# Reordered tile loop: layer-norm statistics between the convolution sums, transposes ahead of their own convolution, and input loads issued after the band transfer

### What is the reference?

```python
x = x + ln(s4conv(ln(x)))             # x: (1, 8192, 4096)
x = x + ln(ffn(ln(x)))
# s4conv: y = causal convolution of each row (length 4096) with K, + D * u;  K = S4 kernel
#         from Lambda, p, q, B, Ct, step (64 states)
# ffn:    x @ kernel(4096x4096) + bias + (x @ A_eff.T) @ B_eff.T + (x @ A_s.T) @ B_s.T
#         A_eff, B_eff: the gated sum of 16 LoRA matrices of rank 32
```

### Which lines change?

- Loads: tile 2 of the input, the fourth block of LoRA A and the four blocks `lb0` of LoRA B are issued after the band transfer has landed, not ahead of it.
- VectorE: the eight statistics pieces of tile i+1 stand between the eight `ya` sums of tile i; its aggregate follows them and its finish comes ahead of the sum that makes x1. The statistics of tile i+2 at the end of iteration i, and those of tile 1 ahead of the loop, are gone.
- TensorE: the transposes of tile i stand in its own convolution, two groups ahead of the chunk that needs them; ScalarE evicts them in the same order.
- GpSimd: `norm2(i-1)` comes ahead of `norm1(i+1)`, in one loop with the first weight blocks.
- The LoRA product in iteration i is that of tile i-2, not i-1; the gated selection matrices `ghl` are built after the prologue's squarings, `ln1_finish(0)` one step sooner; the last filler matmul of a group in the prologue is 256 columns wide, not 512.

```diff
             s.dma_start(out=xb[1][:, :], in_=u[P:2 * P, :]).then_inc(d_u[1], 16)
-            s.dma_start(out=xb[2][:, :], in_=u[2 * P:3 * P, :]).then_inc(d_u[2], 16)
 
             def transpose2(t_i):
...
+            s.wait_ge(d_band, 16)
+            s.dma_start(out=xb[2][:, :], in_=u[2 * P:3 * P, :]).then_inc(d_u[2], 16)
...
-            for k in range(4):
+            for k in range(3):
                 load_lora_a(k)
-            for k in range(4):
-                g.dma_start(out=lb0[:, LB0 * k:LB0 * k + LB0], in_=lora_bt[P * k:P * k + P, 0:LB0]).then_inc(d_lb0, 16)
...
             norm1(0)
+            g.wait_ge(d_band, 16)
+            load_lora_a(3)
+            for k in range(4):
+                g.dma_start(out=lb0[:, LB0 * k:LB0 * k + LB0], in_=lora_bt[P * k:P * k + P, 0:LB0]).then_inc(d_lb0, 16)
...
+            for i in range(TT + 1):
+                if i < NG // 2:
+                    for j in (2 * i, 2 * i + 1):
+                        g.dma_start(out=lbuf[:, GW * j:GW * j + GW], in_=wblock(0, j)).then_inc(d_w[j], 16)
+                if i >= 1:
+                    norm2(i - 1)
+                if i + 1 < TT:
+                    norm1(i + 1)
             n5 = 0
-            for kg in range(6 * NG):
+            for kg in range(NG, 6 * NG):
...
-                if kg < NG and j % 2 == 0:
-                    norm1(j // 2 + 1)
-                    if j >= 2:
-                        norm2(j // 2 - 1)
-                if kg == NG:
-                    for t_i in range(NG // 2 + 1, TT + 2):
-                        if t_i < TT:
-                            norm1(t_i)
-                        norm2(t_i - 2)
-                if kg >= NG:
-                    g.wait_ge(t_w, WG * (kg - NG + 1))
+                g.wait_ge(t_w, WG * (kg - NG + 1))
...
-            def keep_busy(count):
+            def keep_busy(count, last=CH):
 
                 for _k in range(count):
-                    t.matmul(out=pax[:, :], lhsT=tra[:, 3 * CH:3 * CH + P], rhs=tra[:, 3 * CH:4 * CH], start=True, stop=True)
+                    w = CH if _k + 1 < count else last
+                    t.matmul(out=pax[:, 0:w], lhsT=tra[:, 3 * CH:3 * CH + P], rhs=tra[:, 3 * CH:3 * CH + w], start=True, stop=True)
...
             def conv(t_i):
+                if t_i >= 1:
+                    transpose_group(t_i, 0)
+                    transpose_group(t_i, 1)
                 for cc in range(NCH):
...
-                    if t_i + 1 < TT:
-                        transpose_group(t_i + 1, cc)
+                    if t_i >= 1 and cc + 2 < NCH:
+                        transpose_group(t_i, cc + 2)
...
-                if 3 <= i < TT:
-                    lora_a_product(i - 1)
-                if i == TT + 1:
-                    lora_a_product(TT - 1)
+                if 4 <= i < TT + 2:
+                    lora_a_product(i - 2)
...
-            for gg in range(NCH):
-                bn_piece(1, gg)
-            ln1_aggregate(1)
-            ln1_finish(1)
...
-                    if 1 <= i < TT - 1:
-                        ln1_finish(i + 1)
...
-                        if i + 1 < TT and gg in DVE_TR:
-                            v.wait_ge(t_tr, NCH * (i + 1) + gg + 1)
-                            v.tensor_copy(out=trout(i + 1, gg), in_=ptr[:, :]).then_inc(v_tr, 1)
+                        if i + 1 < TT:
+                            bn_piece(i + 1, gg)
+                    if i + 1 < TT:
+                        ln1_aggregate(i + 1)
...
                     ln_var(v_ly, LY * i + 1, smy, nvy, i)
+                    if i + 1 < TT:
+                        ln1_finish(i + 1)
...
-                if i + 2 < TT:
-                    for gg in range(2):
-                        bn_piece(i + 2, gg)
...
-                if i + 2 < TT:
-                    for gg in range(3, NCH):
-                        bn_piece(i + 2, gg)
-                    ln1_aggregate(i + 2)
...
+            def evict_tr(t_i, g_i):
+                s.wait_ge(t_tr, NCH * t_i + g_i + 1)
+                s.activation(out=trout(t_i, g_i), in_=ptr[:, :], func=AF.Identity).then_inc(a_tr, 1)
...
                     yq = ysq[i % 2]
-                    if 1 <= i < TT - 1:
-                        s.wait_ge(v_l1, L1 * (i + 1) + 1)
-                        s.activation(out=sd1[:, i + 1:i + 2], in_=mv1[:, 2 * i + 3:2 * i + 4], func=AF.Sqrt,
-                                     bias=epsc[:, :]).then_inc(a_sd1, 1)
+                    if i >= 1:
+                        evict_tr(i, 0)
+                        evict_tr(i, 1)
                     for gg in range(NCH + 1):
-                        if i + 1 < TT and gg - 1 in ACT_TR:
-                            s.wait_ge(t_tr, NCH * (i + 1) + gg)
-                            s.activation(out=trout(i + 1, gg - 1), in_=ptr[:, :], func=AF.Identity).then_inc(a_tr, 1)
+                        if i >= 1 and 1 <= gg < NCH - 1:
+                            evict_tr(i, gg + 1)
...
+                    if i + 1 < TT:
+                        s.wait_ge(v_l1, L1 * (i + 1) + 1)
+                        s.activation(out=sd1[:, i + 1:i + 2], in_=mv1[:, 2 * i + 3:2 * i + 4], func=AF.Sqrt,
+                                     bias=epsc[:, :]).then_inc(a_sd1, 1)
...
-                if 3 <= i < TT or i == TT + 1:
-                    evict_ax(min(i - 1, TT - 1))
+                if 4 <= i < TT + 2:
+                    evict_ax(i - 2)
...
```

More of the change, by code:

```diff
@@ L37 @@
 WARM_BAND = 10
-ACT_TR = (0, 1, 2, 3, 4, 5, 6, 7)
-DVE_TR = ()
 NCV = 3
@@ L282, in tr_done @@
                 return (a_tr, g_i // 2 + 1) if g_i % 2 == 0 else (v_tr, g_i // 2 + 1)
-            if g_i in ACT_TR:
-                return a_tr, 4 + len(ACT_TR) * (t_i - 1) + ACT_TR.index(g_i) + 1
-            return v_tr, 4 + len(DVE_TR) * (t_i - 1) + DVE_TR.index(g_i) + 1
+            return a_tr, 4 + NCH * (t_i - 1) + g_i + 1
         x1buf = [0, 0, 1, 0, 1, 0, 1, 0]
@@ L514, in _ @@
                 if i != N_XO + 1:
-                    keep_busy(1 if 7 <= i <= N_XO else 2)
+                    keep_busy(1 if 7 <= i <= N_XO else 2, 256)
             t.wait_ge(v_sq, N_SQ)
@@ L850, in _ @@
                     ln1_aggregate(0)
-                if i == 12:
+                if i == 11:
                     ln1_finish(0)
@@ L862, in _ @@
                     v.tensor_tensor(out=blo[:, :], in0=b128[:, :], in1=bhi[:, :], op=OP.subtract).then_inc(v_bias, 1)
[L863 to L869, removed]
                 if i >= LOG_L:
@@ L882, in _ @@
                 v.tensor_copy(out=trout(0, g_i), in_=tr_bank0[1][:, :]).then_inc(v_tr, 1)
-            for gg in range(NCH):
-                bn_piece(1, gg)
-            ln1_aggregate(1)
-            ln1_finish(1)
+            for k in range(4):
+                v.tensor_scalar(out=ghl[:, NS * k:NS * k + RANK], in0=sel, scalar1=gq[:, k:k + 1], scalar2=None,
+                                op0=OP.mult).then_inc(v_g, 1)
+                v.wait_ge(v_g, 2 * k + 1)
+                v.scalar_tensor_tensor(out=ghl[:, NS * k + RANK:NS * k + NS], in0=sel, scalar=gq[:, k:k + 1],
+                                       op0=OP.mult, in1=ghl[:, NS * k:NS * k + RANK], op1=OP.subtract).then_inc(v_g, 1)
             v.wait_ge(t_tb, 1)
@@ L952, in _ @@
                     ln_var(v_l2, L2 * i + 1, sm2, nv2, i)
-                    if i + 2 < TT:
-                        bn_piece(i + 2, 2)
                     v.wait_ge(a_sd2, i + 1)
                     ln_bias(v_l2, L2 * i + 2, sm2, sd2, rs2, nb2, i)
-                if i + 2 < TT:
-                    for gg in range(3, NCH):
-                        bn_piece(i + 2, gg)
-                    ln1_aggregate(i + 2)
             for oc in range(1, NF):
@@ L1039, in _ @@
                 s.activation(out=trout(0, g_i), in_=tr_bank0[0][:, :], func=AF.Identity).then_inc(a_tr, 1)
-            s.wait_ge(v_l1, L1 + 1)
-            s.activation(out=sd1[:, 1:2], in_=mv1[:, 3:4], func=AF.Sqrt, bias=epsc[:, :]).then_inc(a_sd1, 1)
             for i in range(TT + 3):
```

### Where does the old version spend its time?

One profiled execution on the slowest core, in us unless ns is written; L12 is line 12 of the kernel. 1 busy time (PEld: TensorE's weight loads), 2 busy tenths in 40 slices (PEclk: granted clock), 3 DMA queues, 4 the chain that ended last, 5 costly groups with the idle time before them and its releaser, 6 DMA issues.

```text
span 727.9 us, 10314 instructions; the slowest of 8 cores (720.4 to 727.9 us)
## 1 busy us (share of the span) xinstructions
PE 620.5 (85%) x3522; PEld 321.8 (44%) x3587; DVE 258.6 (36%) x619; ACT 219.4 (30%) x505; POOL 110.4 (15%) x123
## 2 busy tenths in 40 slices
PE   7977183376867999899999999999999999999990
PEld 3745052254544554444344444444444444444440
DVE  5665656746467562000200020030030224444433
ACT  2115374563656663000310020030030331333333
POOL 3023134050430422220011110030000000000000
PEclk9998587779988999999999999999999999999996
DMA  7998358869369476699999997499996099999996
GB/s 202 243 169 130 119 136 213 208 213 281 118 194 261 102 190 202 100 164 162 168 201 186 149 202 121 82 184 156 174 212 215 25 275 301 279 277 291 289 288 215
DMA packets 60281, 140.05 MB, mean 192 GB/s; under 512 B 36579, under 2 KB 37028, under 8 KB 55588
## 3 DMA queue, kind: packets, MB, share of 16 engines
q1 hardware_dynamic: 48950, 96.78, 44.8%
q0 software_dynamic: 11136, 42.47, 36.8%
q10 hardware_dynamic: 144, 0.13, 0.1%
HBM read 129.26 MB, written 44.06 MB: 238 GB/s over the span
## 4 chain that ended last, share of the span: by engine, by line
PE 49%; DMA 21%; DVE 13%; ACT 6%; issue 5%; POOL 4%; SPq 1%; DVEq 0%; ACTq 0%; POOLq 0%
PE pffn L654 26%; DMA fr<-f_scr 10%; PE pffn L690 5%; PE pffn L661 4%; PE pff L592 3%; DMA lbuf<-wk 3%; DVE x1a L1000 3%; DVE bnst L809 3%; DVE xb L920 2%; PE pax L470 2%; POOL n1b L407 2%; ACT tra L1064 2%; DMA n2fm<-n2b 2%; DVE x1b L1000 2%; DMA xb<-u 2%
## 5 line engine op out<-in xcount | busy, mean ns | idle before, releaser
L654 PE MATMUL pffn<-lbuf,n2fm 128*128 128x512 bf16 x877 | 193.2, 379 | 2.4 <-DMA lbuf<-wk 1.3
L654 PEld LDWEIGHTS pffn<-lbuf,n2fm 128*128 128x128 bf16 x896 | 87.5, 98 | 107.7 <-issue 2.8
L690 PE MATMUL pffn<-w,n2fm 128*128 128x512 bf16 x504 | 112.7, 379 | 0.4
L969 DVE TENSOR_SCALAR_CACHE_REDUCE fst<-pffn 128x512 f32<-128x512 f32 x32 | 22.1, 692 | 213.9 <-PE pffn L665 213.9
L1106 ACT ACTIVATE fjunk<-fst 128x512 bf16<-128x512 f32 x32 | 20.1, 630 | 210.4 <-DVE fst L969 210.4
L690 PEld LDWEIGHTS pffn<-w,n2fm 128*128 128x128 bf16 x512 | 50.1, 98 | 60.5
L531 PE MATMUL ptr<-eyeb_s,n1b 128*128 128x128 bf16 x240 | 25.9, 237 | 53.1 <-POOL n1b L407 51.1
L904 DVE SCALAR_TENSOR_TENSOR ya<-xb,ds,pconv 128x512 f32<-128x512 f32 x64 | 47.8, 747 | 49.8 <-PE pconv L559 46.0
L407 POOL TENSOR_SCALAR n1b<-xb,rs,nb 128x1024 bf16<-128x1024 f32 x32 | 37.8, 1190 | 153.8 <-DVE ds L822 153.8
L592 PE MATMUL pff<-lbuf,n2fm 128*128 128x512 bf16 x249 | 56.2, 379 | 4.9 <-DMA lbuf<-wk 2.8
L450 POOL DMA_DIRECT2D lbuf<-wk x48 | 25.8, 537 | 212.1 <-PE pffn L654 159.7
(11 more groups left out here) (195 smaller groups left out, 611.8 us busy)
## 6 DMA issues: line engine op xcount, KB each, us to landing
lbuf<-wk POOLq DMA_DIRECT2D x48, 512.0 KB, 14.1
xb<-u SPq DMA_DIRECT2D x8, 2048.0 KB, 13.4
x_scr<-xb SPq DMA_DIRECT2D x8, 2048.0 KB, 7.3
f_scr<-fst SPq DMA_DIRECT2D x40, 256.0 KB, 8.3
x1a<-x_scr SPq DMA_DIRECT2D x5, 2048.0 KB, 10.4
fr<-f_scr SPq DMA_DIRECT2D x8, 1280.0 KB, 12.0
y<-x1a SPq DMA_DIRECT2D x20, 512.0 KB, 7.8
w<-wk POOLq DMA_DIRECT2D x16, 512.0 KB, 16.3
```

The source lines that it names most:

```text
L654: i = t.matmul(out=pffn[t2][:, :], lhsT=fmcol(f, t2), rhs=lbuf[:, 512 * f:512 * f + 512], start=(f == 0), stop=False)
L690: t.matmul(out=pffn[n % 8][:, :], lhsT=fmcol(f, t2), rhs=wsrc[:, 512 * f:512 * f + 512], start=(f == 0), stop=False)
```

### How long did it take before?

| what | value |
|---|---|
| time, median of 3 runs | 735.62 us (730.29 to 765.98) |
| the profiled execution's own time | 729.42 us |
| its span (slowest core, core 0) | 727.9 us |
| spans of the eight cores | 720.4 to 727.9 us |
| PE busy | 620.5 us (85%) |
| DVE, ACT, POOL busy | 258.6, 219.4, 110.4 us |

### Faster or slower?

New time over old: 1.0061, so slower.

| | before | after |
|---|---|---|
| median of 20 runs | 733.16 us | 738.43 us |
| ratio after / before, 95% interval | | 1.0061 [1.0036, 1.0087] |
| own time of the profiled execution | 729.42 us | 740.68 us |
| span of its slowest core | 727.9 us | 739.1 us |
| span of its fastest core | 720.4 us | 699.4 us |

What follows compares the result with a forecast made beforehand. The prediction took a chain through all engines, not one engine, to bound the tile loop. Its sum: 729.4 - 45 (statistics) + 3 (last transposes) - 8 (band transfer) + 9 (DMA) = 688 us, range 675 to 707.

Steps and rivals of the forecast that it cites:

- the statistics leave the path between two tiles: Tile loop: five statistics pieces (2.99 us) leave the path and fill VectorE's waits between sums; six periods save 45 us.
- periods of 22.5 us: Tile loop: modelled on one 20.5 us stretch without statistics, plus up to eight times 0.60 us on VectorE, partly in idle time.
- the band transfer shortens once loads are held back from it: Ahead of the loop: 128 KB took 11.71 us beside loads; 4 us with them held back, saving 8 us.
- the last convolution gets its own transposes back: End of the tile loop: the last tile's convolution has its own transposes inside it again, 3 us lost.
- DMA is the brake: Tile loop: DMA works 22.4 us per period, no less than the new period, and held loads join it; 9 us lost.
- The way to slower that I named: Tile loop: crowded queues keep periods at 29 us, late input and weights stall VectorE and TensorE, 755 us; slower 0.02.

### Why was the prediction wrong?

I had forecast 688 us from 729.4: the statistics leave the path between two tiles (45 us saved, with periods of 22.5 us), the band transfer shortens once loads are held back from it (8 us saved), the last convolution gets its own transposes back (3 us lost), and crowded queues take back 9 us. The measured outcome is 738.4 us, 0.6% slower than before.

**The main cause: on most cores the DMA transpose of the first tile falls into a crawl, a state in which all transfers of the core together, the transpose and the weight blocks beside it, move at a quarter of the usual rate.** On core 5 its packets took 48.8 us instead of 5, and 50 us of the loop ran at 60 GB/s where an undisturbed core had 246. SyncE's queue was held by the transpose for 36.82 us, so the store of tile 1, the load of tile 4 and with them the whole loop stood still. The metric is the slowest core: 739.1 us, while cores without the crawl took 699.4 to 702.4. With weight blocks kept out of the first transpose the kernel took 711.9 us with its cores within 8 us; with the prologue's loads put back early it took 711.5; with one more weight block issued ahead of the transpose all eight cores crawled and it took 742.6 (1.0104 of the kernel before, not clear of the 1.0061 of the change).

**What makes the crawl.** The runs show that it needs weight blocks, loaded through GpSimd's software queue, that are still to move when the transpose begins. Without them beside it the first transpose took 4.3 to 5.3 us, and with 0 to 5 software packets and a whole input load just ahead of it 5.2 to 6.9 us. Neither half of the change makes it alone: the loads held back in the old loop gave first transposes of 8.9 to 10.4 us, as before the change. Weight packets as such aren't enough either: before the change 200 to 215 of them met each first transpose, already moving when it began and soon through, and it took 8.4 to 10.5 us.

I had taken the end of the input load for a needed third party. That isn't shown, and the packets speak against it. Three cores before the change had 23 to 29 packets of 16 KB beside the first transpose and needed 10.0 to 10.2 us; two cores of the run with one more block had 25 and 26 and needed 18.6 and 39.0. In the crawl itself, for 31.5 to 45.1 us on four cores, no packet of the load or of a store moved, and on a core of the run with one more block the crawl set in 7 us after the load's last packet. With tile 3 of the input loaded after the transpose there was no crawl of the first one, but there its weight packets were soon through as well. What the traces show in common is packets of new weight blocks that set in while the transpose is under way; no run tests that order by itself. How it works inside the DMA engines, and how much it takes, stays open: in the changed kernel the second transpose, beside 248 to 288 software packets on the same five cores, took 9 to 13 us.

**The step that failed: "DMA is the brake", at a cost of 9 us.** I had seen that the DMA share of 0.76 over 29.5 us left no room in a period of 22.5 us, and that the held loads join it. I had priced this as a mean: so much work, so little room. What came was a collision at one point, which cost core 5 some 38 us against the cores without it, on cores whose software queue was not yet dry when the transpose began and not on those where it was at 94 us. A mean over the loop can't show it, and neither can the trace of one core. Held back, 4 MB in all of input, LoRA A and LoRA B left the prologue, where the transfers had 47 us of slack beside the squarings of the convolution kernel, and the LoRA loads among them put the weight blocks back in the software queue. The way to slower that I named (crowded queues, a late input load, everything stalled) is what happened on core 5, there at 739 us; I gave it 2 in 100, which was far too little.

**The period, mis-sized.** Even undisturbed it took 25.4 us, not 22.5, over six periods 17 us more; the 9 us meant for crowded queues cover half of that. From the first convolution to the transposes of the last tile core 2, one of the cores without the crawl, took 175.4 us after the change and core 0 took 200.5 before: 25 us saved, where 45 less 9 had been forecast. The prologue gave 7.9 us, and what comes from there on took 6 us longer, where I had put 3 for the transposes of the last convolution. Together that makes the 701.1 us of core 2. With the crawl gone the kernel as a whole took 711.5 or 711.9 us, still above the 707 us of my range, though each of these runs pays something of its own: the band transfer back at 12.4 us in one, a wait of 24.05 us for late weight blocks in the other. I took the model from the last period before the change, 20.5 us, which ran at a granted clock of 1.00, and in which the next tile's transposes were already done inside the current convolution. But the change puts the transposes into their own convolution, which gives that lead back: after the third normalisation 4.7 us pass until VectorE's sums flow. The granted clock of the six periods after was 0.77 to 0.92. The x1 sum took 5.4 us beside GpSimd's normalisation, which I had put at no cost, where its two halves took 4.7 before. Statistics between the sums cost little: the sums follow each other every 1.26 us, the same as before. Issuing the first two evictions earlier on ScalarE, with the loads early, made it 1.4% slower (0.9897 of the kernel before against 0.9755), since its squares then waited for GpSimd; what would shorten the period stays open.

**The band transfer, right in its total by luck.** It fell from 11.71 to 6.5 us, 5.2 us where I had taken 7.7. Another 2.9 us came from a shorter prologue, which I had left out (ScalarE's last conversion ahead of the band transfer starts at 43.45 us on core 2 and started at 46.37 us before), so that the first convolution began 7.9 us sooner, as forecast. But holding the loads alone, in the old loop, gave nothing (0.9995 [0.9976, 1.0015]): the statistics of tile 1 filled the time gained. And with the loads early again the whole kernel takes 0.9755 of the time before, with them held 1.0061, although the band transfer is back at 12.4 us. So the loads kept away from a transfer of 128 KB cost far more, by the crawl, than they gave.

**What was right:** that statistics could go between the sums and out of the path between tiles. The change without its held loads is worth 2.4% (0.9755 [0.9725, 0.9785]), about 18 us, of which some 3 us are the shorter prologue.

On how queues share an engine, the Trainium skill says in "DMA: Bandwidth & Descriptors", section "Queues, rings and completion order", that each engine goes round robin between its queues, a packet at a time. The kernel before agrees: while weight packets lasted, core 0 moved 34 to 53 transpose packets a microsecond beside 45 to 53 software packets. The crawl doesn't follow from taking turns: on core 5 there were 80 transpose packets a microsecond to 5.7 weight packets, and why the weights moved so slowly isn't shown.

### What carries over to other kernels?

Before moving loads to a later point, look at what they will stand ahead of in the same queue, and which transfer will then meet the backlog; a short transfer on the path is a poor reason to give up the slack of a prologue. Price crowded queues by the worst meeting, not by the mean share, and look at every core after a change: here a spread of 40 us between cores that do the same work was the sign of a collision, and keeping one party away (the weights, or the backlog) was worth 22 us (0.976 of the kernel before in place of 1.006), where the shorter band transfer gave 5. When a stretch of the old trace is taken as a model of the new loop, ask which work of the next tile it had already behind it.

### What did the runs show of the hardware?

- In what follows the crawl is the state in which a DMA transpose and the weight blocks beside it together move at a quarter of the usual rate. A DMA transpose of 128 x 4096 two-byte elements takes 4 to 8 us for its packets when alone or next to an input load, 8 to 11 us when it meets about 200 packets of weight blocks that were moving before it began, and 18.6 to 48.8 us in the crawl. In the crawl all transfers of a core together moved 45 to 64 GB/s on cores 0, 4, 5 and 6, for 31.5 to 45.1 us. Small shifts decide which cores fall into it: the three without it had their first transpose packet at 96.9 to 97.7 us, the five others at 99.8 to 101.0 us.
- The queue that issues a transpose is held until about three fifths of its packets have gone (2323 to 2715 of 4096 for the first transposes of all cores before and after the change): 11.99 us on core 2 and 36.82 us on core 5. A plain store held it for 0.51 us on core 2, but for 11.78 us on core 5, where it was issued at 127.00 us into the crawl. Whatever stands behind on that queue waits as long.
- GpSimd's normalisation of a tile into n1b took 4.72 us before, after VectorE's statistics and with one sum of 0.75 us beside it, and 8.86 us when it started with VectorE's x1 sum. GpSimd's timeline before (core 0):

```profile
118.92 4.72 POOL L407 TENSOR_SCALAR n1b<-xb,rs,nb 128x1024 bf16<-128x1024 f32 x4 [20.88 <-DVE ds L822]
```

and after (core 2):

```profile
91.06 8.86 POOL L402 TENSOR_SCALAR n1b<-xb,rs,nb 128x1024 bf16<-128x1024 f32 x4 [11.55 <-DVE ds L821]
```

The Trainium skill states in "SBUF — State Buffer", section "Terms", that VectorE and GpSimd share one pair of ports under an exclusive lock; the trace agrees in direction. VectorE's second x1 half took 3.11 us, the first 2.37.
